# Attention with a mixture of experts: the value product in three float32r passes, its operand split in separate steps, and a new order of steps

### Which function is being tuned?

```python
q, k, v = x @ Wq, x @ Wk, x @ Wv            # 16 query heads, 4 kv heads, D = 128
qs, ks = softmax(q), softmax(k)
gl = log_sigmoid(k) / 16
# recurrence, per head
S = S * exp(gl_t)[..., None] + ks_t[..., None] * v_t[..., None, :]
o_gla_t = einsum('bhk,bhkv->bhv', qs_t, S)
# causal attention, per head, with rotary q and k
attn = softmax(where(causal, rope(q) @ rope(k).T * D ** -0.5, min))
y = attn @ v
out = layernorm(x + (0.5 * y + 0.5 * o_gla) @ Wo)
```

### What does the change do?

- The values (`v_h`, `v_l`) and the turned probabilities (`pt_h`, `pt_l`) are split into high and low float32r halves, and a value product is three float32r passes where it was one fp32 product (two instructions in the trace).
- Off the diagonal ScalarE rounds the turned tile out of PSUM (in T) and VectorE takes the low half from the same bank (step L), which is released only then. On the diagonal VectorE applies the triangle into `pt_full`, two places; ScalarE makes the high half (step H) and GpSimd the low half (step L).
- Outputs: ScalarE writes `o_h` straight from PSUM and VectorE `o_l`; the copy `o_raw` and GpSimd's part go.
- x comes already turned from DRAM and is split by ScalarE and VectorE; its 64 transposes on TensorE go.
- A score row longer than 512 is done in two equal halves where it was 512 and the rest.
- Each wait is for the count that a named step reaches. The loop over a body of 16 slots becomes one plan of all units; a slot may hold steps of the unit before (-) or after (+). Weights share one raw buffer, there is one `v` in place of two, and q tiles have three places of half a head.

The core of the diff:

```diff
+def spread(i):
+
+    w = (i + 1) * P
+    return [(0, 0, w)] if w <= 512 else [(0, 0, w // 2), (512, w // 2, w // 2)]
+
+
+def in_halves(t, i, stride=512):
+
+    w = (i + 1) * P
+    if w <= 512:
+        return t[:, 0:w]
+    return t[:, 0:2 * stride].rearrange("p (a w) -> p a w", a=2)[:, :, 0:w // 2]
...
     (1, 1): (
-        "T0 Qnorm S2 T1 GS0 S3 Wq M2 T2 QG0 QG1 P0 T3 Qrope E2 OA0 P1 R2 P2 GS1 Qrsum M3 Kexp T4 GE T5 OA1 N2 Qmax "
-        "E3 P3 T6 T7 R3 s0 m0 e0 s1 N3 m1 P4 P5 r0 P6 Kdecay s2 e1 r1 m2 P7 n0 Qe0 QT0 C QT1 e2 n1 O"
+        "s0- P0- N2- R3- Qnorm P1- P2- m0- s1- m1- Kmax- e0- r0- e1- QG0 r1- Kln- L3- P3- C- S2 S3 M2 E2 Kgate- QG1 O- N3- T0 T1 "
+        "H1 s0 L0 M3 OA0 T2 n0- E3 n1- T3 H3 L1 L2 Qmax P0 R2 P1 T4 T5 H5 Qrope R3 L3 s1 L4 OA1 m0 Qe0 Qe1+ P2 N2 P3 L5 T6 T7 L6 "
+        "N3 e0 r0 Qgate+ H7 m1 L7 P4 P5 T0+ Wq n0 T1+ s2 m2 P6 Kexp GS0 GS1 Qrsum H0+ L0+ e1 r1 H1+ GE Kdecay e2 T2+ R2+ P7 C "
+        "Krec+ QP0+ QP1+ S3+ Kscale+ O H2+ M3+ QT0 QT1 L1+ OA2+ P0+ E3+ R3+ T3+ s0+ n1 N2+ N3+ m0+ e0+"
     ),
     (2, 0): (
-        "Krec T0 S3 T1 Qe1 Kscale T2 T3 M3 s0 P0 P1 E3 Qgate P2 R2 N2 R3 P3 m0 QP0 N3 OA2 s1 m1 e0 QP1 ST0 OA3 e1 "
...
     if name == "TURN":
-        return {"ring_full": 1, ("ring_dve" if is_diagonal(step[1][2], step[3]) else "ring_act"): 1}
+        return {"ring_full": 1, ("ring_dve" if is_diagonal(step[1][2], step[3]) else "turn_high"): 1}
+    if name in ("HIGH", "LOW"):
+        diagonal = is_diagonal(step[1][2], step[3])
+        return {("diag_high" if name == "HIGH" else "diag_low"): 1} if diagonal else {"turn_low": 1}
...
-        "CARRY": {"o_full": 1, "o_act": 1}, "O_SPLIT": {"split_act": 1, "split_pool": 1}, "WO_SPLIT": {"wo_act": 1, "wo_dve": 1},
+        "CARRY": {"o_full": 1, "o_high": 1}, "O_LOW": {"o_low": 1}, "WO_SPLIT": {"wo_act": 1, "wo_dve": 1},
...
+        w_room = sb("w_room", [P, CT * GD])
+        w_raw = {"kv": w_room[:, 0:CT * 2 * D].rearrange("p (c n) -> p c n", c=CT), "q": w_room[:, :].rearrange("p (c n) -> p c n", c=CT)}
+        wo_raw = w_room[:, CT * 2 * D:].rearrange("p (h n) -> p h n", h=PAIR)
...
-        v_sb = [sb(f"v{g}", [P, NT, D]) for g in range(2)]
+        v_sb = sb("v", [P, NT, D])
+        v_h, v_l = (sb(f"v_{n}", [P, NT, D], F32R) for n in "hl")
...
-        pt = sb("pt", [P, RING, QW])
-        o_raw = sb("o_raw", [P, NU, QW])
+        pt_h, pt_l = (sb(f"pt_{n}", [P, RING, QW], F32R) for n in "hl")
+        FULL = 2
+        pt_full = sb("pt_full", [P, FULL, QW])
         o_h, o_l = (sb(f"o_{n}", [P, PAIR, T], F32R) for n in "hl")
...
+        def after(eng, sem, step, less=0):
+
+            if step in reached:
+                eng.wait_ge(sems[sem], reached[step][sem] - less)
...
+                    for c in range(CT):
+                        sp.dma_start(x_stage(c, half), xt[b, :, c, half * QW:(half + 1) * QW]).then_inc(x_in[half], 16)
...
-                if name == "XT":
-                    n = 4 * step[1]
-                    if n == 0:
-
-                        if p is None:
-                            pe.wait_ge(ident_in, 16)
-                        pe.wait_ge(x_in, 32 if p is None else b * (32 * PAIRS) + p * 32 + 64)
-                    for i in range(4):
-                        tile, c = (n + i) % NT, (n + i) // NT
-                        last = pe.transpose(bank[:, i * P:(i + 1) * P], x_stage(tile // 4)[:, tile % 4, c * P:(c + 1) * P], ident[:, :])
-                    last.then_inc(full, 1)
+                    history.append((by, tally[by].n + counts(step).get(by, 0)))
+                if name == "TURN" and not is_diagonal(step[1][2], step[3]):
+                    turns[step[2]] = len(history) - 1
+                    history[-1] = None
+                if name == "LOW" and not is_diagonal(step[1][2], step[3]):
+                    history[turns[step[2]]] = ("turn_low", tally["turn_low"].n + 1)
                 if name in ("KV", "QPROJ"):
                     if step[1] == 0:
-                        wait("w_dve")
-                        wait("ring_dve")
+                        if name == "KV" and step[2] == 0:
+                            pe.wait_ge(ident_in, 16)
+                        after(pe, "w_dve", ("W_SPLIT", "kv" if name == "KV" else "q", step[2]))
+                    after(pe, "xt_dve", ("XT", 2 * (step[1] // (2 if name == "KV" else 4)) + 1, step[2] // KV * KV))
...
-                    for a in range(0, (i + 1) * P, 512):
-                        w = min(512, (i + 1) * P - a)
+                    for at, a, w in spread(i):
                         for k, (qs, ks) in enumerate(((q_h, k_h), (q_h, k_l), (q_l, k_h))):
...
                 if name == "PV":
                     (g, h, u), n, j = step[1:]
                     if n == 0:
-                        wait("o_act")
-                    wait_at(*turns[n])
+                        before = units_before(g, h, u) - 1
+                        after(pe, "o_low", ("O_LOW", (before // (G * NU), before // NU % G, before % NU)))
+                        after(pe, "v_dve", ("V_SPLIT", u, g))
+                    after(pe, "diag_low" if is_diagonal(u, j) else "turn_low", ("LOW", (g, h, u), n, j))
                     a = max(j - UNIT * u, 0) * P
-                    pe.matmul(o_bank[:, a:], v_sb[g][:, j, :], pt[:, n % RING, a:], start=(n == 0), stop=False,
-                              skip_group_check=True).then_inc(sems["pv"], 1)
+                    for k, (v, prob) in enumerate(((v_h, pt_h), (v_l, pt_h), (v_h, pt_l))):
+                        last = pe.matmul(o_bank[:, a:], v[:, j, :], prob[:, n % RING, a:], start=(n == 0 and k == 0), stop=False,
+                                         skip_group_check=True)
+                    last.then_inc(sems["pv"], 1)
...
+                if name == "V_SPLIT":
+                    part = slice(4 * step[1], 4 * step[1] + 4)
+                    after(act, "pv", ("PV", (step[2] - 1, G - 1, NU - 1), NT - 1, NT - 1))
+                    act.activation(v_h[:, part, :], v_sb[:, part, :], ACT.Copy).then_inc(sems["v_act"], 1)
...
-                    act.activation(probs[i][:, :], s_bank[t % 2][:, 0:(i + 1) * P], ACT.Exp, scale=-1.0, bias=neg_max[:, i:i + 1],
+                    old, last = units_before(g, h, u) - NU, max(n for n, j in enumerate(key_order(u)) if j <= i)
+                    after(act, "ring_full", ("TURN", (old // (G * NU), old // NU % G, u), last, key_order(u)[last]))
+                    act.activation(in_halves(probs[i], i, (i + 1) * P // 2), in_halves(s_bank[t % 2], i), ACT.Exp, scale=-1.0, bias=neg_max[:, i:i + 1],
                                    accum_out=row_sum[:, i:i + 1]).then_inc(sems["exp"], 1)
...
-                    pt_free(act, tally, step, b, p)
-                    copy(pt[:, step[2] % RING, :], bank[:, :])
+                    wait("ring_full", 1)
+                    pt_free(act, step)
+                    act.activation(pt_h[:, step[2] % RING, :], bank[:, :], ACT.Copy).then_inc(sems["turn_high"], 1)
+                if name == "HIGH":
+                    (g, h, u), n, j = step[1:]
+                    a = (j - UNIT * u) * P
+                    after(act, "ring_dve", ("TURN", *step[1:]))
+                    pt_free(act, step)
+                    act.activation(pt_h[:, n % RING, a:], pt_full[:, full_place(step), a:], ACT.Copy).then_inc(sems["diag_high"], 1)
...
                 if name == "CARRY":
                     g, h, u = step[1]
                     wait("o_full", 1)
-                    wait("split_pool")
-                    act.activation(o_raw[:, u, :], o_bank[:, :], ACT.Copy, scale=0.5).then_inc(sems["o_act"], 1)
-                if name == "OUT_PROJ":
-                    projected[step[1] // (NT // 2 // NU)] = tally["ring_dve"].n + 1
-                if name == "O_SPLIT":
-                    g, h, u = step[1]
-                    wait("o_act")
-                    act.wait_ge(sems["ring_dve"], tally["ring_dve"].base + projected.get(u, 0))
-                    act.activation(o_h[:, h % PAIR, u * QW:(u + 1) * QW], o_raw[:, u, :], ACT.Copy).then_inc(sems["split_act"], 1)
+                    outputs_read(act, g, h, u)
+                    act.activation(o_h[:, h % PAIR, u * QW:(u + 1) * QW], o_bank[:, :], ACT.Copy, scale=0.5).then_inc(sems["o_high"], 1)
                 if name == "WO_SPLIT":
...
+                if name == "TURN":
+                    (g, h, u), n, j = step[1:]
+                    if is_diagonal(u, j):
+                        a = (j - UNIT * u) * P
+                        full_reads.append(None)
+                        made_full[n] = len(full_reads) - 1
+                        if len(full_reads) > FULL:
+                            dve.wait_ge(sems["diag_low"], tally["diag_low"].base + full_reads[-1 - FULL])
+                        dve.tensor_tensor(pt_full[:, full_place(step), a:], bank[:, a:], tri[:, 0:QW - a], ALU.mult).then_inc(sems["ring_dve"], 1)
+                    else:
+                        banks[n] = bank
```

(142 more changed lines are left out.)

317 lines of the change are left out of this document (155 added, 162 removed), and 19 rows, old and new, of tables (SLOTS, START).

### Where does the old version spend its time?

One profiled execution on the slowest core, in us unless ns is written; L12 is line 12 of the kernel. 1 busy time (PEld: TensorE's weight loads), 2 busy tenths in 40 slices (PEclk: granted clock), 3 DMA queues, 4 the chain that ended last, 5 costly groups with the idle time before them and its releaser, 6 DMA issues. The chain is left out here.

```text
span 1386.7 us, 22413 instructions
## 1 busy us (share of the span) xinstructions
PE 1318.5 (95%) x8020; PEld 1094.6 (79%) x8020; DVE 847.4 (61%) x1873; ACT 791.0 (57%) x1966; POOL 758.8 (55%) x532
## 2 busy tenths in 40 slices
PE   6599999999999999999999999999999789999997
PEld 5478888878887888788878887888778568888886
DVE  2667676676767665867576667666766454533233
ACT  4367566665756675657666756676565355423232
POOL 0566556655765575746565656665585325524242
PEclk9799999999999999999999999999999989999999
DMA  5000001000000100000001000000002010000000
GB/s 172 14 16 17 8 1 46 17 8 1 17 16 9 39 24 1 9 16 17 1 9 46 17 9 1 9 1 9 1 9 107 9 48 1 16 1 16 0 16 16
DMA packets 22957, 27.35 MB, mean 20 GB/s; under 512 B 3504, under 2 KB 20144, under 8 KB 22464
## 3 DMA queue, kind: packets, MB, share of 16 engines
q1 hardware_dynamic: 22848, 25.93, 5.8%
HBM read 23.83 MB, written 2.10 MB: 19 GB/s over the span
## 5 line engine op out<-in xcount | busy, mean ns | idle before, releaser
L851 POOL TENSOR_TENSOR probs<-probs,row_rec 128x128 f32<-128x128 f32 (+7 forms) x256 | 330.2, 1301 | 250.7 <-DVE row_rec L782 250.7
L571 PE MATMUL o_bank<-pt,v 128*128 128x512 f32 (+3 forms) x768 | 289.4, 489 | 0.0
L676 ACT ACTIVATE probs<-s_bank,row_negmax 128x128 f32<-128x128 f32 (+7 forms) x256 | 189.2, 739 | 100.1 <-DVE row_negmax L777 98.7
L777 DVE CUSTOM_DVE_ANT_0 s_bank<-s_bank,causal 128x128 f32<-128x128 f32 (+7 forms) x256 | 193.6, 759 | 57.0 <-PE s_bank L543 56.9
L556 PE MATMUL ring<-ident,probs 128*128 128x128 f32 x1152 | 180.8, 273 | 4.7 <-DVE pt L787 3.6
L556 PEld LDWEIGHTS ring<-ident,probs 128*128 128x128 f32 x1152 | 141.2, 141 | 54.7 <-issue 33.4
L543 PE MATMUL s_bank<-k_th,q_th 128*128 128x512 f32 (+3 forms) x384 | 162.6, 423 | 2.0 <-DVE q_tl L718 1.5
L571 PEld LDWEIGHTS o_bank<-pt,v 128*128 128x128 f32 x768 | 129.2, 190 | 40.1 <-issue 26.9
L787 DVE TENSOR_TENSOR pt<-ring,tri 128x512 f32<-128x512 f32 (+3 forms) x256 | 116.8, 480 | 37.8 <-PE ring L562 37.1
L543 PE MATMUL s_bank<-k_tl,q_th 128*128 128x512 f32 (+3 forms) x384 | 134.3, 350 | 0.0
L543 PE MATMUL s_bank<-k_th,q_tl 128*128 128x512 f32 (+3 forms) x384 | 134.0, 349 | 0.0
(11 more groups left out here) (193 smaller groups left out, 3310.1 us busy)
## 6 DMA issues: line engine op xcount, KB each, us to landing
k_room<-_attn_hidden_states_dram SPq DMA_DIRECT2D x8, 512.0 KB, 4.5
wq_raw<-in_L_attn_Wq_dram SPq DMA_DIRECT2D x8, 512.0 KB, 3.8
wo_raw<-in_L_attn_Wo_dram SPq DMA_DIRECT2D x16, 256.0 KB, 2.7
xs<-_attn_hidden_states_dram SPq DMA_DIRECT2D x1, 2048.0 KB, 11.0
q_room<-in_up_dram SPq DMA_DIRECT2D x1, 1792.0 KB, 7.0
k_room<-in_up_dram SPq DMA_DIRECT2D x1, 1792.0 KB, 11.8
down_raw<-in_down_dram SPq DMA_DIRECT2D x1, 1792.0 KB, 7.3
out_dram<-z SPq DMA_DIRECT2D x3, 512.0 KB, 2.9
```

Of the source, the lines that this page charges most:

```text
L571: pe.matmul(o_bank[:, a:], v_sb[g][:, j, :], pt[:, n % RING, a:], start=(n == 0), stop=False, skip_group_check=True).then_inc(sems["pv"], 1)
L676: act.activation(probs[i][:, :], s_bank[t % 2][:, 0:(i + 1) * P], ACT.Exp, scale=-1.0, bias=neg_max[:, i:i + 1], accum_out=row_sum[:, i:i ...
L777: dve.tensor_tensor_reduce(scores, scores, causal[:, T - (i + 1) * P:], -1.0, 3e38, ALU.add, ALU.min, neg_max[:, i:i + 1]).then_inc(sems[" ...
L851: pool.tensor_tensor(probs[i][:, :], probs[i][:, :], row_rec[:, i:i + 1].to_broadcast([P, (i + 1) * P]), ALU.mult).then_inc(sems["norm"], 1)
```

### What were the times without the change?

| | |
|---|---|
| time, median of 3 runs | 1388.66 us (1388.3 to 1390.11) |
| time of the profiled execution | 1388.68 us |
| its span | 1386.7 us |
| TensorE busy | 1318.5 us, 95%, 8020 matmuls |
| VectorE busy | 847.4 us, 61% |
| ScalarE busy | 791.0 us, 57% |
| GpSimd busy | 758.8 us, 55% |
| mean granted TensorE clock | 0.985 of full speed |

### Faster or slower?

| | before | after |
|---|---|---|
| time, median | 1388.66 us | 1342.27 us (1342.21 to 1343.01) |
| span of the profiled execution | 1386.7 us | 1340.5 us |
| TensorE busy | 1318.5 us, 8020 matmuls | 1277.8 us, 8340 matmuls |
| VectorE busy | 847.4 us | 1021.7 us |
| ScalarE busy | 791.0 us | 854.8 us |

The account below looks back on a forecast made before the run. TensorE was taken to set the pace; its work falls by 40 - 15 + 5 + 7 = 37 us and new waits add 8, so 1388.7 - 37 + 8 = 1360 us, range 1338 to 1382.

Parts of the forecast that it names:

- TensorE's price: Over the whole change: TensorE's summed work falls by 37 us (40 - 15 + 5 + 7), and the time with it.
- the bound: From 60 to 1085 us TensorE sets the pace, busy 1006 of 1025 us; what leaves TensorE leaves the time.
- the main mechanism: Value products: three float32r passes replace one fp32 product, 0.17 us less at 512 wide, 40 us over 32 heads.
- the switching cost: On TensorE, going from fp32 transposes back to float32r at some 6 of 12 products per head costs 15 us.
- the even halves of a score row: Scores: even halves of the 640-wide row save about 0.15 us per head, 5 us.
- the waits: Fixed orders, a longer diagonal chain and turned tiles holding one of three banks longer add 8 us of new waits.
- the start: Only the 64 dropped transposes of x were counted, 7 us less, partly in the start.
- The strongest rival: GpSimd's low halves come late in each of 64 units, over 0.9 us each, 60 us in all; slower had chance 0.10.
- VectorE's new work: 128 low halves, 64 low output parts and 16 value splits of 0.69 us each add 143 us on VectorE.

### Why was the prediction right, and where its terms were off?

Forecast were 1360 us, 29 us less, by TensorE's price; measured were 1342.27 us, 46 us less. The direction, the bound and the main mechanism held. The time lies 4 us above the lower end of the range from 1338 to 1382, and four of the terms were off: the switching cost and the even halves of a score row were set too high, the waits and the start too low. These misses went both ways and partly cancelled, so it is in part luck that the number landed in the range.

**The main cause: the value products are cheaper on the engine that sets the pace.** The forecast was 40 us less, by 0.87 us for an fp32 product 512 wide and 0.70 us for three float32r passes, and nothing gained by narrower products than 384. From the end of one matmul to the end of the next the trace has 2 x 429 ns and 3 x 233 ns; in total the value products went from 250.3 to 213.5 us, 37 us less. The narrow ones were not nothing: 256 wide they went from 28.0 to 24.9 us, and 128 wide from 14.1 up to 19.0. With the three passes alone in the kernel before, no low halves made, the time fell from 1388 to 1363 us; with the fp32 product put back into the changed kernel it rose from 1342 to 1366 us. So this part gives 23 to 25 us of the 46, whichever side it is taken from, and the rest of the change gives the other 21 to 23. The Trainium skill, FP8 and Floating Point Precision, section TensorE Precision Notes, says that true FP32 is four passes through the array. The trace agrees roughly: a quarter of the 858 ns is 215 ns, near the 233 ns of a float32r pass. Four such passes against three would save a quarter; the 512-wide product saves 0.16 of 0.86 us, under a fifth. At 128 wide a float32r pass takes as long as half an fp32 product (111 ns each), so three passes cost more than the one product there.

**Switching between fp32 and float32r: forecast 15 us, and no cost shows.** The forecast took 0.31 us for the first float32r pass behind transposes, against 0.23 for the next, as distances between starts. The start of such a pass is drawn while the matmul ahead is still ending. In the kernel before, eight transposes stand ahead of such a pass:

```profile
500.80 1.03 PE L456 MATMUL ring<-ident,q_rot 128*128 128x128 f32 x8
501.60 0.48 PE L543 MATMUL s_bank<-k_th,q_th 128*128 128x512 f32 x1
501.91 0.39 PE L543 MATMUL s_bank<-k_tl,q_th 128*128 128x512 f32 x1
```

The transposes start 0.11 us apart, but the last of them starts only 0.03 us ahead of the pass (501.57 and 501.60). The 0.08 us more behind this start are the 0.08 us less ahead of it, and the forecast counted the one without the other. From end to end the pass takes 0.23 us (501.84 to 502.07 in the unrounded records), and the median over the 512-wide value passes behind an fp32 operation is 0.23 to 0.24 us, no more than within a run of passes. The other way, the first product with the carried states behind a value product takes 160 ns where it took 112, 42 times, 2 us. This isn't a cost of the change either. It shows behind passes that are 128 wide, also before another float32r pass, and the first of such passes takes 61 ns where the next take 112. The kernel before has the same 50 ns on the 39 value products that follow 128-wide score passes. The term of 15 us failed; it hid as much of the gain.

**New waits: forecast 8 us, measured 15.** The forecast had VectorE near 85%, GpSimd near 80% and ScalarE near 75% of the attention; they stand at 88, 78 and 72%. (It read the other engines as 64 to 68% busy before; GpSimd was at 62%.) The price was put on new chains that arrive late. What grew is of another kind as well: with the three passes alone in the kernel before, and nothing added on any other engine, TensorE's work behind the first turned block fell by 34 us and 10 us more lay above its pace, 4 with an empty pipeline and 5 by matmuls at a granted clock of 1.2 GHz. In the changed kernel the clock stays full there, and of its 15 us 4 are an empty pipeline and 11 are read as short waits with a matmul still in the pipeline. An engine that is 95% busy hides how near the others follow.

**The strongest rival, GpSimd's low halves coming late, did not happen, but the same chain costs far more in another order.** The forecast gave the rival 1411 us; TensorE stood with an empty pipeline for these low halves for 3.6 us. With the high and low steps directly behind each turn, the same work and the same order on TensorE, the kernel took 1499 us: ScalarE waited 253 us for VectorE's triangles where it is 75, and the exponentials and normalisations behind those waits came late. TensorE waited 0.4 us for GpSimd's low halves there, so that isn't the rival's mechanism. Some 36 us of the loss are matmuls at a granted clock of 1.2 GHz, which TensorE has in the attention of that kernel and not in the changed one. The distance between a turn, its high half and its low half in the written order is worth 156 us.

**The start was left out of the sum, and it gives a third.** The forecast had 7 us for 64 transposes of x, partly in the start; they cost 9.5 us, 4 of them ahead of the first turned block. The first turned block of probabilities starts at 60.1 us where it was 75.8. Before, the first key and value projections began at 14.1 us, behind transposes and a wait for their split; after, they are TensorE's first work, at 8.6 us, and the trace puts the wait for them down to the load of the identity matrix. The changed kernel with the old order of the start took 1352.6 us, so the order is worth 10 us; in the old kernel the same new order cost 5 us. The granted clock is part of both: ahead of the first turned block, matmuls at 1.2 GHz took 7.9 us more than their pace before and 4.5 after, 8.8 in the changed kernel with the old order, and 12.0 in the old kernel with the new one. Of the 16 us at the start 3 are this, 9 are less time with an empty pipeline and 3 are less work. From 45 to 71 us the granted clock was 0.63 of full speed before, a mean over stretches at 2.4 GHz and at 1.2 GHz, with TensorE busy 15 of 26 us, and after it was 0.87 with 20 busy. Windows of the kernel after, busy time and instructions of each engine, then the granted clock (PEclk), the DMA share and GB/s:

```profile
core 0: us, PE busy (x) PEld busy (x) DVE busy (x) ACT busy (x) POOL busy (x), PEclk, DMA share, GB/s
20.00:45.00 25.00, 16.30 (x83) 12.91 (x81) 15.96 (x23) 15.92 (x48) 14.14 (x8) 0.93 0.09 31
45.00:71.00 26.00, 20.47 (x113) 17.40 (x112) 22.05 (x53) 17.22 (x51) 16.79 (x15) 0.87 0.00 1
```

The same stretches of the kernel before:

```profile
20.00:45.00 25.00, 17.84 (x80) 13.69 (x79) 9.84 (x11) 13.96 (x34) 5.84 (x3) 0.92 0.41 127
45.00:71.00 26.00, 15.04 (x71) 12.79 (x72) 20.01 (x42) 11.94 (x35) 12.92 (x10) 0.63 0.00 0
```

**Even halves of a score row: forecast 5 us, about 2 us came out.** With score rows longer than 512 done as 512 and the rest again, the changed kernel took 1344.2 us. The work grew by 5.5 us, and 3 us of waits went. The 2 us are less than the spread among runs of the kernel before, so their size is uncertain.

What stays open: how the remaining 8 us of the start divide between the turned x and the loads, why the new order lost time in the old kernel by the clock, how much of the 23 us beside the value product comes from waits by named steps within the units, and whether a longer ring or a third place for the full tile would take the 15 us of waits.

### What carries over to other kernels?

Price matmuls by the distance between their ends, per kind and width, and over a whole run of them; the start of a pass may be drawn early, and one distance between starts charges a cost that isn't there. When work leaves the engine that sets the pace, take off what the engines close behind it will give back: here a third of it came back, as waits and as a lower granted clock, seen from both sides. Look at the granted clock along with the waits, since an order that leaves TensorE idle can cost in both. When a value passes three engines ahead of its use, write its steps apart in the order of each engine. A wait for the count reached so far can take in work that nobody asked for, as in the old kernel with the new order of the start, where the first key and value projection waited 2.9 us for the split of the query weights; what waits that name their step are worth in all, no run here shows.

### What did the runs show of the hardware beside this?

A subtraction of two SBUF operands on VectorE took from 0.68 to 2.82 us for the same 128x512 elements. The values' low part `v_l`, 16 times in the changed kernel: 680 ns with no GpSimd operation beside it, 675 ns once where it started first and a GpSimd operation began 0.17 us later, 1.95 us in seven cases behind the start of a GpSimd normalisation, and 2.80 to 2.82 us in seven behind the start of a product of `q_soft` and `q_gate`. Timeline of VectorE and of GpSimd at one of the long ones:

```profile
324.39 2.81 DVE L755 TENSOR_TENSOR v_l<-v,v_h 128x512 fp32r<-128x512 f32 x1
```

```profile
324.27 2.38 POOL L940 TENSOR_TENSOR q_soft<-q_soft,q_gate 128x1024 f32<-128x1024 f32 x1
```

and of VectorE alone, GpSimd idle:

```profile
454.75 0.68 DVE L755 TENSOR_TENSOR v_l<-v,v_h 128x512 fp32r<-128x512 f32 x1
```

GpSimd's product ends at 326.65 and the subtraction at 327.20, 0.55 us later, and in the seven cases of 1.95 us it is 0.54 us: what the trace shows is as if VectorE waited until GpSimd was done, and then did its work. The Trainium skill, SBUF — State Buffer, section SBUF: two separate sides, calls the port pair of the two an exclusive lock held for the whole instruction, against a VectorE operation with two SBUF inputs. The trace agrees. The low half that VectorE takes from PSUM (L789) shows nothing of it: 666 to 692 ns over 128, 103 of them with a GpSimd operation beside. The forecast had priced all of VectorE's new work at 0.69 us; for the 16 value splits it was 35 us busy in place of 11.
